# The output product takes the key/value banks of PSUM, and TensorE's order in a batch is changed

## The diff under test

The output product's name `ps_o` now stands for the two banks of keys and values. TensorE's order in a step becomes output, query product, turn of x1, sums of keys and values, logits. The waits follow: the query product waits until the queries of the batch before have been read (`qlo_ready`), the keys and values of a batch wait until x1 of the batch two before them has been read out of the banks, and the output product waits until the tiles of keys and values made ahead of it have been read (`kv_ready`).

```diff
-    ps_o = ps_qo[:, :, :].rearrange("p a (b d) -> p (a b) d", d=D)
+    ps_o = ps_kv[:, :, :].rearrange("p a (b d) -> p (a b) d", d=D)
...
                     if J * m + j > 1:
                         pe.wait_ge(kv_ready, J * m + j - 1)
+                    if j == 0:
+                        after(pe, "x1_ready", m - 1)
                     to = ps_kv[:, j % 2]
...
             def q_product(m, i, par):
                 if m == 0:
                     pe.wait_ge(s["gates_ready"], 1)
-                after(pe, "x1_ready", m)
+                after(pe, "qlo_ready", m)
...
                 pe.wait_ge(s["qhi_ready"], m + 1)
+                pe.wait_ge(kv_ready, min(J * m + 2 * J, J * B))
                 for j in range(J):
...
             pipeline(pe, [(x_turned, 2), (kv_tiles, 1), (second_turned, 1), (router_columns, 1), (ranks, -1),
-                          (router_sums_of, 0), (q_lengths, 0), (output, 0), (kv_sums, 1),
-                          (x1_turn, 0), (q_product, 1), (route, 0)], (-1, row_products), (-1, setup_waits))
+                          (router_sums_of, 0), (q_lengths, 0), (output, 0), (q_product, 1),
+                          (x1_turn, 0), (kv_sums, 1), (route, 0)], (-1, row_products), (-1, setup_waits))
```

## What the kernel has to compute

```python
sa, ca, ga, sb, cb, gb = modulation(c)          # rows for each batch; |ga|, |gb| at least 0.25
h = layernorm(x) * (1 + ca) + sa
q, k, v = split(h @ Wqkv + bqkv)                # 256 features each
q = q / norm(q);  k = k / norm(k)
kv = sum(k * v, over the tokens of the batch)   # one row of 256
x = x + ga * ((q * kv) @ Wout + bout)           # this is x1 in the kernel
h = layernorm(x) * (1 + cb) + sb
scores = softmax(h @ router_w)                  # 8 experts
w, e = top_k(scores, 2)
out = x + gb * (sum of w_k * expert_{e_k}(h) + bias)   # capacity 1024 tokens for each expert and choice
```

## Baseline

| what | before |
|---|---|
| time, median of 3 runs | 1181.11 us |
| the profiled execution: time | 1182.64 us |
| the profiled execution: span | 1180.9 us |
| busy, share of the span: PE, DVE, ACT, POOL | 93%, 52%, 47%, 53% |
| PE busy of 40 us, window 100 to 140 us | 39.25 us |
| PE busy of 40 us, window 220 to 260 us | 39.23 us |
| PE busy of 40 us, window 60 to 100 us; DMA share there | 33.20 us; 0.92 |
| DVE busy, ACT busy of 40 us, window 220 to 260 us | 32.72 us, 27.48 us |
| granted TensorE clock, windows 100 to 340 us | 1.00 |

### Profiler output for the unedited kernel

How to read it: one execution, slowest core, us unless ns; L and a number is a source line. 1 busy time by engine, 2 the same in 40 slices (tenths; PEclk the granted TensorE clock), 3 DMA queues, 4 the chain that set the end, 5 groups by cost and what they waited for, 6 DMA issues and landing times.

```text
span 1180.9 us, 19252 instructions
## 1 busy us (share of the span) xinstructions
PE 1103.7 (93%) x7158; PEld 984.1 (83%) x7158; DVE 615.0 (52%) x1519; ACT 557.6 (47%) x901; POOL 622.3 (53%) x661
## 2 busy tenths in 40 slices
PE   6897999999996099999999999999999999999995
PEld 4786888888885079999999999999999999999995
DVE  7476888888876144444434434434433543444342
ACT  3565767676753064434434434444434533443330
POOL 1013546354555462557557565574574664855745
PEclk9998999999996589999999999999999999999998
DMA  8995675767864352323522432432432332322312
GB/s 304 328 291 161 154 200 151 184 172 158 251 137 133 97 177 90 112 75 101 163 85 91 160 103 76 152 120 72 151 102 89 130 120 85 110 79 78 103 55 71
DMA packets 55581, 161.53 MB, mean 137 GB/s; under 512 B 11317, under 2 KB 19976, under 8 KB 53440
## 3 DMA queue, kind: packets, MB, share of 16 engines
q0 software_dynamic: 29184, 83.40, 25.8%
q1 hardware_dynamic: 26304, 76.91, 18.7%
HBM read 101.61 MB, written 67.83 MB: 143 GB/s over the span
## 4 chain that ended last, share of the span: by engine, by line
PE 64%; DMA 0%; DVE 0%; issue 0%; ACT 0%; POOL 0%; POOLq 0%
PE ps_y L1236 10%; PE ps_y L1238 10%; PE ps_y L1237 10%; PE ps_h L1222 10%; PE ps_h L1224 10%; PE ps_h L1223 10%; PE ps_x L1208 2%; DMA xin<-expert_in 0%; DVE xT_lo L1260 0%; ACT xT_hi L1165 0%; POOL out_dram L1135 0%; DVE y L1286 0%; DVE y L1293 0%; POOLq L1135 0%
## 5 line engine op out<-in xcount | busy, mean ns | idle before, releaser
L1275 DVE TENSOR_TENSOR g_lo<-g,g_hi 128x1024 fp32r<-128x1024 f32 x128 | 156.9, 1226 | 409.5 <-ACT g_hi L1184 409.5
L1180 ACT ACTIVATE g<-ps_h 128x1024 f32<-128x1024 f32 x128 | 131.2, 1025 | 413.4 <-PE ps_h L1224 413.4
L1236 PE MATMUL ps_y<-w_hi,g_hi 128*128 128x256 f32 x1024 | 291.6, 285 | 0.7 <-issue 0.7
L1238 PE MATMUL ps_y<-w_hi,g_lo 128*128 128x256 f32 x1024 | 288.5, 282 | 0.0
L1237 PE MATMUL ps_y<-w_lo,g_hi 128*128 128x256 f32 x1024 | 287.9, 281 | 0.0
L1135 POOL DMA_INDIRECT out_dram<-y,ids x128 | 136.6, 1067 | 207.5 <-DVE y L1293 173.7
L339 POOL DMA_INDIRECT expert_in<-h,row x128 | 132.3, 1033 | 170.8 <-DVE h L923 94.7
L1222 PE MATMUL ps_h<-xT_hi,w_hi 128*128 128x512 f32 x512 | 203.3, 397 | 2.5 <-DVE xT_lo L1260 2.5
L1224 PE MATMUL ps_h<-xT_hi,w_lo 128*128 128x512 f32 x512 | 202.9, 396 | 0.0
L1223 PE MATMUL ps_h<-xT_lo,w_hi 128*128 128x512 f32 x512 | 202.4, 395 | 0.0
L1236 PEld LDWEIGHTS ps_y<-w_hi,g_hi 128*128 128x128 f32 x1024 | 192.8, 188 | 4.9 <-issue 0.8
(11 more groups left out here) (174 smaller groups left out, 1688.4 us busy)
## 6 DMA issues: line engine op xcount, KB each, us to landing
expert_in<-zeros SPq DMA_DIRECT2D x16, 1040.0 KB, 15.4
xin<-expert_in SPq DMA_DIRECT2D x32, 520.0 KB, 3.7
w_raw<-in_L_ffn_w SPq DMA_DIRECT2D x16, 1024.0 KB, 6.0
xt<-in_L_attn_x SPq DMA_DIRECT2D x16, 512.0 KB, 6.2
xt<-gates_dram POOLq DMA_DIRECT2D x16, 512.0 KB, 9.6
out_dram<-x SPq DMA_DIRECT2D x16, 512.0 KB, 5.2
out_dram<-gates_dram POOLq DMA_DIRECT2D x16, 512.0 KB, 7.5
gates<-gates_dram SPq DMA_DIRECT2D x16, 384.0 KB, 6.3
```

Of the source, the lines that this page charges most:

```text
L1236: pe.matmul(to, g_hi[:, par, f, rows], w2_hi[:, w, f], start=(f == 0), stop=False)
L1238: last = pe.matmul(to, g_lo[:, par, f, rows], w2_hi[:, w, f], start=False, stop=(f == FC - 1))
L1275: dve.tensor_tensor(g_lo[:, m % 2, 2 * q:2 * q + 2], g[:, q % 2], g_hi[:, m % 2, 2 * q:2 * q + 2].bitcast(F32), ALU.subtract).then_inc(glo ...
```

## On the chip

The edit cost 0.85% of the run time.

The change made the kernel slower: 1191.83 us, median of 7 runs (1189.07 to 1194.64), against 1181.11 us in 7 runs of the kernel before (1178.73 to 1186.66) on the same chip; the ratio is 1.0085, 95% interval 1.0065 to 1.0106. The profiled execution took 1191.54 us, its span is 1189.7 us.

A forecast was written before the change was run, and what follows sets the result against it. TensorE, nearly always issuing, was taken to set the first stage's pace. About 12 batches at 0.22 us (2.6 us) plus perhaps 1 us of the start gave 1181.1 - 3.6 = 1177.5 us, range 1173.5 to 1180.8.

The forecast's parts named there:

- the change does not shorten any instruction. It removes a wait: First stage, TensorE: instructions keep their durations in batches of about 20.6 us; only the wait for x1 goes.
- The wait for x1: TensorE arrives 0.22 us too early for x1's turn; 3.2 us in 14 waits disappears, counted as 2.6 us over 12 batches.
- The slide of ScalarE's and VectorE's chain: After x1's turn: ScalarE's copy starts near 254.4 instead of 253.64 us, VectorE's neg_mr to wo_g slides to about 256.1 to 257.8.
- a chain that just fits: VectorE's slid chain ends at about 257.8 us, and the logit product releases VectorE at about 257.9 us.
- The way to a slower kernel that I named: ScalarE's and VectorE's chain 0.4 us longer than read; kv wait 0.2 us later in 13 batches, 1183.7 us; slower 0.07.
- The start: First two batches and earlier first query product: perhaps 1 us gained, after a late load swallows up to some 2 us.
- a load of x bound by DMA: Late load near 96 us holding VectorE, behind TensorE's 6.8 us kv wait; swallows up to some 2 us of early gains.

## Looking back

### Why the prediction was wrong

**The cause of the measured outcome.** The new order puts TensorE's thin products (128 columns or fewer) side by side: turn of x1, sums with one column, logits with eight columns, turn of x, about 6 us from one wide product (512 columns) to the next. In that run the granted clock falls from 1.00 to 0.50 (2.4 to 1.2 GHz) in every batch, for 3 to 7 us, and the mean from 100 to 340 us is 0.89 where it was 1.00. A batch takes 21.85 us where it took 20.62 us; over 13 batches that is 15.7 us lost, against 7.0 us gained at the start in the profiled executions, and the kernel went from 1181.1 to 1191.8 us (forecast: 1177.5 us). With the same instructions, split so that six wide products part the thin ones, the clock is 1.00 from 100 to 340 us, a batch takes 20.32 us and the kernel 1176.3 us. With the banks changed and the old order it took 1182.5 us and a batch 20.62 us, so the banks and the new waits are not the cause.

**The step that failed: "the change does not shorten any instruction. It removes a wait", with every duration kept.** The forecast's sum took the durations of the kernel before, all at a granted clock of 1.00, as given in any order, and had no term for the clock. The run showed it at 0.89, and 1.23 us more in each batch where the sum had 0.22 us less. The clock was a result of the old order: the query product, 2.7 us of wide work, stood between the turn of x1 and the logits. The profile before showed the full clock in this stage, and I read that as a constant. The change moved thin work out from between wide work, and that had to be priced as a mechanism of its own.

**The wait for x1: right.** I expected 0.22 us a batch to go. The wait is gone (2.7 us in 12 waits from 100 to 340 us before, none after). Its worth shows in the kernel that keeps the clock: 0.30 us in a batch, a little over the 0.22 us of the wait.

**The slide of ScalarE's and VectorE's chain: right.** I expected the copy of x1 about 0.8 us later behind the output product, and a chain that just fits. ScalarE waited 4.21 us for the turn instead of 3.47 us, 0.74 us later, and VectorE was still 0.37 us early for the logits. The way to a slower kernel that I named, that this chain is 0.4 us longer than read and makes TensorE wait for kv, didn't happen: with the clock kept (the thin run split) that wait is 11.3 us in 240 us, against 11.1 us before. I had the rival in the wrong place.

**The start: under-sized.** I allowed 1 us, and up to 2 us swallowed by a load of x bound by DMA. The first copy of x1 came 5.4 us earlier and the third 7.0 us earlier. The first query product began 5.15 us earlier, since it no longer stood behind sums that waited 1.72 us for `mod_cols`, and it ran at full clock (0.23 us from one product to the next, 0.43 us before). The loads were not a fixed point in time either: they are issued when x1 is ready, so that x1's advance moved them. The DMA share from 40 to 60 us rose from 0.84 to 1.00, and VectorE had the late x that I placed near 96 us at 94.34 us before and at 88.07 us after, which cut TensorE's longest wait from 6.8 to 3.2 us. In part the gain is the state of the clock in the two executions, as the turn ahead of the first query product was already 1.5 us earlier; in other kernels with the query product, or half of it, ahead of the sums the third copy started up to 4.4 us later than in the changed one.

**Rivals.** That TensorE is slowed because it has no pause left falls by two runs: three pauses a batch put back into the changed kernel gave a clock of 0.86 and 1215.4 us, and the kernel with the split run has no wait for x1 and a clock of 1.00. The first run weighs more, as the second still waits for kv like the kernel before. That thin neighbours are what matters is borne out from the other side too: adding to the run two and four wide products that nothing reads raised the clock from 0.89 to 0.92 and 0.96, and the batch stayed at 21.8 us with up to 0.93 us more work in it.

**What stays open.** Which property of the thin products the clock answers to was not taken apart: their columns, the share of time in which columns stream, or single groups among them, such as the two turns, which are transposes and not plain products. With the sums moved ahead of the query product the clock still fell in six of 11 batches, but there a wait of 1.35 us for ScalarE stood in their place (the kernel took 1201.6 us), so that the sums' part is open too. Nor is it shown how long such a run may be. The runs show single cases: thin runs of 2.5 us parted by 1.5 us of wide work kept 1.00 from 100 to 340 us; parted by 0.5 or 0.9 us they had falls in seven and five of 11 batches; the changed kernel's of about 6 us had one in each.

### What to carry to other kernels

When TensorE's order is changed to remove a wait, look at what the new neighbours stream, not only at what they wait for: thin products (turns, sums by a one-column product, logits) belong between wide ones. Read the granted clock beside the durations, and ask of every duration in a sum whether it holds in the new order. If a wait has to be covered, look whether part of a wide product is enough. Here half of the query product and half of the sums covered the wait for x1, and the other half of the query product was left to part the thin ones; that turned a change of +0.85% into one of -0.54%.

### What the runs showed of the hardware

In the changed kernel the granted clock falls to half while TensorE's row shows no gap at all (240 us busy of 240 us, mean clock 0.89); the last work before the fall at 105.6 us was 4.3 us of products with 128, 1 and 8 columns. The Trainium skill, page "TensorE: Matmul & The Clock Gate", section "HAM oscillation — how this bites in real kernels", tells of the clock falling in waits for DMA; here it fell where there was none. At half clock a 512-column product follows the one before it after 0.42 us instead of 0.23 us. A weight load takes 0.33 us there instead of 0.19 us. And where TensorE was made to wait for its own product of just before, it stood for 0.55 us each time ahead of a tile of keys and values (9.9 us in 18), and for 0.32 us ahead of the query product (3.2 us in 10).
